# A three-layer gated graph network: the input added ahead of tanh, and the order of items and setup changed

## What was changed

The input x is added to kept (z times the last state, in SBUF), in the step in which tanh runs; before, it was added to the fresh part in PSUM, a step later. The result is then kept minus the fresh part. The order of the items is changed at the start, layer 3 follows three groups behind layer 1 instead of four, and the tables of steps for the first groups follow. State (1, 2) is bounced instead of turned. States that are used three items later (SOON: here (1, 0), (2, 0), (2, 14) and (2, 15)) are turned one step earlier, behind r's input part. Three of the first turnings of layer 1's inputs stand behind z's input part. In the steps that begin no item, the reset stands ahead of the new state. In the setup, n's input rows are scaled by ScalarE, the low halves of groups 0 and 1 are made by VectorE, and the gate constants are made earlier.

```diff
-ORDER = ([(1, 0), (1, 1), (1, 2), (1, 3), (2, 0), (2, 1), (1, 4), (2, 2), (3, 0), (1, 5), (2, 3), (3, 1)]
-         + [i for g in range(6, GROUPS) for i in ((1, g), (2, g - 2), (3, g - 4))]
-         + [(2, GROUPS - 2), (2, GROUPS - 1)] + [(3, g) for g in range(GROUPS - 4, GROUPS)])
+ORDER = ([(1, 0), (1, 1), (1, 2), (2, 0), (1, 3), (2, 1), (3, 0)]
+         + [i for g in range(4, GROUPS) for i in ((1, g), (2, g - 2), (3, g - 3))]
+         + [(2, GROUPS - 2), (2, GROUPS - 1)] + [(3, g) for g in range(GROUPS - 3, GROUPS)])
...
-BOUNCED_STATES = [(1, g) for g in range(3, GROUPS - 1)]
+BOUNCED_STATES = [(1, g) for g in range(2, GROUPS - 1)]
...
-NORM_A = steps_of({0: -1, 1: 0, 2: 0, 3: 1, 4: 3, 5: 4, 6: 6}, 8)
-NORM_B = steps_of({0: -1, 1: 0, 2: 0, 3: 1, 4: 4, 5: 5}, 7)
-NORM_LATE = (2, 3)
-TURN0 = {0: -1, 1: 0, 2: 1, 3: 2, 4: 4}
+NORM_A = steps_of({0: -1, 1: 0, 2: 1, 3: 2, 4: 4, 5: 5, 6: 6}, 8)
+NORM_B = steps_of({0: -1, 1: 0, 2: 1, 3: 3, 4: 5, 5: 6, 6: 7}, 7)
+TURN0 = {0: -1, 1: 0, 2: 1, 3: 3, 4: 6}
+TURN0_AT_END = (1, 2, 3)
+LOW_BY_VECTOR = (0, 1)
...
-TURN_USERS = sorted([(m, 1, (0, g)) for g, m in TURN0.items()] + [(AT[i] + 3, 0, i) for i in TURNED_STATES])
+SOON = [i for i in TURNED_STATES if AT[i[0] + 1, i[1]] - AT[i] == 3]
+TURN = {i: AT[i] + 2 if i in SOON else AT[i] + 3 for i in TURNED_STATES}
+TURN_USERS = sorted([(m, 3 if g in TURN0_AT_END else 2, (0, g)) for g, m in TURN0.items()]
+                    + [(m, 1 if i in SOON else 0, i) for i, m in TURN.items()])
...
             def step(m, back):
-                it, b1, _, b3 = back
+                it, b1, _, _ = back
                 if it is not None:
                     aggregate(it)
                     hidden_parts(it)
-                if b3 is not None and b3 in TURNED_STATES:
-                    turn(b3)
+                for what in at_step(TURN, m):
+                    if what not in SOON:
+                        turn(what)
                 if b1 is not None:
                     input_part_n(b1)
                 if it is not None:
                     input_part_r(it)
+                for what in at_step(TURN, m):
+                    if what in SOON:
+                        turn(what)
                 for g in at_step(TURN0, m):
-                    turn_first(g)
+                    if g not in TURN0_AT_END:
+                        turn_first(g)
                 if it is not None:
                     input_part_z(it)
+                for g in at_step(TURN0, m):
+                    if g in TURN0_AT_END:
+                        turn_first(g)
...
                 for g in at_step(NORM_A, m):
-                    if g not in NORM_LATE:
-                        normalise(g, (0, 1) if NORM_B[g] > m else range(GPG))
+                    normalise(g, (0, 1) if NORM_B[g] > m else range(GPG))
...
             normalise(0, range(GPG))
             nodes0_hi(0)
             scaled_input_rows(Z)
+            scaled_input_rows(NN)
             first_parts0_hi()
...
+            def nodes0_lo(g):
+                dve.wait_ge(s_nodes0_hi, g + 1)
+                dve.tensor_tensor(node0_part(g, 1), normed[:, g % NORM_SLOTS, :], node0_part(g, 0),
+                                  ALU.subtract).then_inc(s_nodes0, 1)
...
                     dve.wait_ge(s_with_x, g + 1)
                     wait_before(dve, s_store[g % SLOTS], g // SLOTS * 16)
-                    dve.scalar_tensor_tensor(out=result[:, g % SLOTS, :], in0=kept[:, n % 2, :], scalar=1.0 / H_SCALE,
-                                             in1=ps_n[n % 2][:, :], op0=ALU.mult, op1=ALU.add).then_inc(s_state, 1)
+                    dve.tensor_tensor(result[:, g % SLOTS, :], kept[:, n % 2, :], ps_n[n % 2][:, :],
+                                      ALU.subtract).then_inc(s_state, 1)
             def with_x(it):
                 _, g = it
-                bank = ps_n[AT[it] % 2]
-                dve.wait_ge(s_fresh, AT[it] + 1)
+                t = kept[:, AT[it] % 2, :]
+                dve.wait_ge(s_kept, AT[it] + 1)
                 dve.wait_ge(s_xt[g % SLOTS], (g // SLOTS + 1) * 16)
-                dve.tensor_tensor(bank[:, :], x_turned[:, g % SLOTS, :], bank[:, :], ALU.subtract).then_inc(s_with_x, 1)
+                dve.scalar_tensor_tensor(out=t, in0=t, scalar=1.0 / H_SCALE, in1=x_turned[:, g % SLOTS, :],
+                                         op0=ALU.mult, op1=ALU.add).then_inc(s_with_x, 1)
...
             def step(m, back):
-                it, b1, b2, b3 = back
-                if b2 is not None:
-                    if b2[0] == LAYERS:
-                        with_x(b2)
+                it, b1, b2, _ = back
+                if b2 is not None and it is not None:
                     new_state(b2)
                 if b1 is not None:
                     reset_part(b1)
+                if b2 is not None and it is None:
+                    new_state(b2)
                 if it is not None:
                     u_lo(it)
                 if m == 0:
                     weights_lo(NN)
                 for what in at_step(FLIP, m):
                     flip(what)
-                for g in at_step(STATS_A, m):
-                    norm_stats(g, range(2) if STATS_B[g] > m else range(GPG))
                 for g in at_step(STATS_B, m):
-                    if STATS_A[g] < m:
-                        norm_stats(g, range(2, GPG))
+                    norm_stats(g, range(2, GPG) if STATS_A[g] < m else range(GPG))
                     norm_moments(g)
                     if g in TURNED_FIRST:
                         mean_and_variance(g)
+                for g in at_step(STATS_A, m):
+                    if STATS_B[g] > m:
+                        norm_stats(g, range(2))
                 for g in at_step(ADJACENCY, m):
                     adjacency(g)
-                if b3 is not None and b3 in TURNED_STATES:
-                    turned_nodes(b3)
+                for what in at_step(TURN, m):
+                    if what not in SOON:
+                        turned_nodes(what)
                 if b1 is not None:
+                    if b1[0] == LAYERS:
+                        with_x(b1)
                     fresh_part(b1)
+                for what in at_step(TURN, m):
+                    if what in SOON:
+                        turned_nodes(what)
+                for g in at_step(NODES0_LO, m):
+                    if g in LOW_BY_VECTOR:
+                        nodes0_lo(g)
                 for g in at_step(TURN0, m):
                     parts0(g)
...
             for g in range(GATES):
                 input_top(g)
             weight_scales()
-            scaled_input_rows(R)
-            scaled_input_rows(NN)
             norm_moments(1)
             mean_and_variance(1)
+            scaled_input_rows(R)
+            gate_constants()
+            nodes0_lo(0)
             first_parts0_lo()
             weights_lo(R)
             weights_lo(Z)
-            gate_constants()
             each(step)
         @block.gpsimd
...
                 if b2 is not None and b2[0] < LAYERS:
                     state_lo(b2)
                 for g in at_step(NODES0_LO, m):
-                    nodes0_lo(g)
+                    if g not in LOW_BY_VECTOR:
+                        nodes0_lo(g)
                 for g in at_step(SHIFT, m):
                     scale_and_shift(g)
                 for g in at_step(STATE0, m):
...
             scale_and_shift(0)
             adjacency(0)
             scaled_hidden_rows(R)
-            nodes0_lo(0)
             scaled_hidden_rows(Z)
             scaled_hidden_rows(NN)
             scale_and_shift(1)
```

More of the change, by code:

```diff
@@ L58 @@
 STATS_A = steps_of({0: -1, 1: -1, 2: 0, 3: 1, 4: 2, 5: 3, 6: 4, 7: 5}, 11)
-STATS_B = steps_of({0: -1, 1: -1, 2: 0, 3: 1, 4: 2, 5: 3, 6: 4, 7: 5}, 10)
-SHIFT = steps_of({0: -1, 1: -1, 2: 0, 3: 1, 4: 2, 5: 3, 6: 5}, 9)
-ADJACENCY = steps_of({0: -1, 1: 0, 2: 1, 3: 2, 4: 4, 5: 7}, 3)
-NORM_A = steps_of({0: -1, 1: 0, 2: 0, 3: 1, 4: 3, 5: 4, 6: 6}, 8)
-NORM_B = steps_of({0: -1, 1: 0, 2: 0, 3: 1, 4: 4, 5: 5}, 7)
-NORM_LATE = (2, 3)
-NODES0_HI = steps_of({0: -1, 1: 0, 2: 1, 3: 2, 4: 4, 5: 5, 6: 7}, 6)
@@ L67 @@
-NODES0_LO = steps_of({0: -1, 1: 0, 2: 1, 3: 2, 4: 4, 5: 5}, 5)
-TURN0 = {0: -1, 1: 0, 2: 1, 3: 2, 4: 4}
-STATE0 = steps_of({0: -1, 1: 1, 2: 2, 3: 3, 4: 5}, 1)
+STATS_B = steps_of({0: -1, 1: -1, 2: 0, 3: 1, 4: 3, 5: 4, 6: 5, 7: 6}, 10)
+SHIFT = steps_of({0: -1, 1: -1, 2: 0, 3: 1, 4: 3, 5: 4, 6: 5}, 9)
+ADJACENCY = steps_of({0: -1, 1: 0, 2: 1, 3: 3, 4: 5}, 3)
+NORM_A = steps_of({0: -1, 1: 0, 2: 1, 3: 2, 4: 4, 5: 5, 6: 6}, 8)
+NORM_B = steps_of({0: -1, 1: 0, 2: 1, 3: 3, 4: 5, 5: 6, 6: 7}, 7)
+NODES0_HI = steps_of({0: -1, 1: 0, 2: 1, 3: 3, 4: 5, 5: 6}, 6)
@@ L70 @@
+NODES0_LO = steps_of({0: -1, 1: 0, 2: 1, 3: 3, 4: 5, 5: 6}, 5)
+STATE0 = steps_of({0: -1, 1: 1, 2: 2, 3: 4, 4: 7}, 1)
+TURN0 = {0: -1, 1: 0, 2: 1, 3: 3, 4: 6}
+TURN0_AT_END = (1, 2, 3)
+LOW_BY_VECTOR = (0, 1)
```

(14 more changed lines are left out.)

## What the kernel has to compute

```python
A = (adj != 0).astype(x.dtype)
h = maximum(layernorm(x), 0)
for i in range(3):
    m = einsum('bnd,de->bne', h, weight[i])
    aggr = einsum('bst,bsd->btd', A, m)
    gi = aggr @ w_ih.T + b_ih          # parts r, z, n
    gh = h @ w_hh.T + b_hh
    r = sigmoid(gi_r + gh_r)
    z = sigmoid(gi_z + gh_z)
    n = tanh(gi_n + r * gh_n)
    h = (1 - z) * n + z * h
return x + h
```

## Baseline

| what | before |
|---|---|
| time, median of three runs | 260.37 us |
| the profiled execution: its own time / span of the trace | 258.25 us / 256.4 us |
| TensorE busy (matmul) | 232.9 us, 91% of the span |
| VectorE busy | 213.3 us, 83% |
| ScalarE busy | 179.6 us, 70% |
| GpSimd busy | 162.2 us, 63% |
| TensorE busy from 10 to 50 us | 30.9 of 40 us |
| TensorE busy from 60 to 200 us | 137.1 of 140 us |
| TensorE busy from 245 us to the end | 3.04 us |
| granted TensorE clock | 1.00 in every stretch up to 245 us |

### Profiler output for the unedited kernel

How to read it: one execution, slowest core, us unless ns; L and a number is a source line. 1 busy time by engine, 2 the same in 40 slices (tenths; PEclk the granted TensorE clock), 3 DMA queues, 4 the chain that set the end, 5 groups by cost and what they waited for, 6 DMA issues and landing times.

```text
span 256.4 us, 4690 instructions
## 1 busy us (share of the span) xinstructions
PE 232.9 (91%) x1479; PEld 119.1 (46%) x1479; DVE 213.3 (83%) x429; ACT 179.6 (70%) x311; POOL 162.2 (63%) x177
## 2 busy tenths in 40 slices
PE   7677787999999999999999999999999999999951
PEld 3333353555444544545454554454454545545510
DVE  2985798799989898998989898979799685775773
ACT  2577759798878786969778687868584856746531
POOL 1965799699758587685958585858464553434230
PEclk9999999999999999999999999999999999999995
DMA  6823332117868575757566566464555626020112
GB/s 240 318 68 118 121 132 70 58 23 209 117 162 196 99 165 112 152 131 140 146 123 162 97 170 106 93 110 111 124 99 132 121 41 123 0 84 3 43 43 80
DMA packets 74281, 29.75 MB, mean 116 GB/s; under 512 B 52624, under 2 KB 64528, under 8 KB 74256
## 3 DMA queue, kind: packets, MB, share of 16 engines
q1 hardware_dynamic: 73968, 28.85, 47.7%
q10 hardware_dynamic: 288, 0.59, 0.6%
HBM read 19.21 MB, written 10.22 MB: 115 GB/s over the span
## 4 chain that ended last, share of the span: by engine, by line
DVE 46%; PE 31%; ACT 7%; issue 6%; POOL 6%; DMA 2%; DVEq 1%; POOLq 0%
DVE ps_n L673 9%; DVE flipped L717 8%; DVE u L659 5%; DVE state L684 5%; ACT ps_n L510 5%; DVE ps_n L698 4%; DVE result L690 4%; PE ps_n L322 3%; DVE ps_n L666 3%; PE ps_turn L419 3%; DVE stats L625 3%; PE ps_n L411 2%; PE ps_n L409 2%; PE ps_n L410 2%; PE ps_n L326 2%
## 5 line engine op out<-in xcount | busy, mean ns | idle before, releaser
L826 POOL TENSOR_TENSOR kept<-z_sb,state 128x512 f32<-128x512 f32 x48 | 61.0, 1270 | 72.4 <-ACT z_sb L496 66.3
L510 ACT ACTIVATE ps_n<-ps_n,w_hid_sb,back_scale 128x512 f32<-128x512 f32 x48 | 35.9, 748 | 54.1 <-PE ps_n L411 54.1
L673 DVE SCALAR_TENSOR_TENSOR ps_n<-z_sb,ps_n 128x512 f32<-128x512 f32 x48 | 33.2, 691 | 22.3 <-ACT ps_n L510 22.1
L496 ACT ACTIVATE z_sb<-ps_z,gate_bias,back_scale 128x512 f32<-128x512 f32 x48 | 37.2, 776 | 4.3 <-PE ps_z L326 4.3
L503 ACT ACTIVATE r_sb<-ps_r,gate_bias,back_scale 128x512 f32<-128x512 f32 x48 | 37.0, 770 | 1.1 <-PE ps_r L326 1.1
L832 POOL TENSOR_TENSOR parts<-state,parts 128x512 f16<-128x512 f32 x32 | 37.4, 1170 | 0.0
L666 DVE SCALAR_TENSOR_TENSOR ps_n<-ps_n,bhn_scaled,r_sb 128x512 f32<-128x512 f32 x48 | 36.0, 750 | 0.0
L659 DVE SCALAR_TENSOR_TENSOR u<-ps_u,u 128x512 f16<-128x512 f32 x48 | 32.6, 680 | 4.0 <-ACT u L516 4.0
L478 ACT ACTIVATE normed<-x_all,shift,inv_std 128x128 f32<-128x128 f32 x64 | 27.5, 492 | 8.6 <-POOL shift L806 8.5
L516 ACT ACTIVATE u<-ps_u 128x512 f16<-128x512 f32 x48 | 28.8, 599 | 0.4 <-PE ps_u L367 0.4
L366 PE MATMUL ps_u<-adj_one,nodes 128*128 128x128 f16 x192 | 26.6, 219 | 0.3 <-DVE nodes L704 0.3
(11 more groups left out here) (102 smaller groups left out, 534.8 us busy)
## 6 DMA issues: line engine op xcount, KB each, us to landing
bounce<-flipped SPq DMA_DIRECT2D x92, 64.0 KB, 1.8
x_all<-in_x_n SPq DMA_DIRECT2D x16, 256.0 KB, 3.2
adj_int<-in_adj SPq DMA_DIRECT2D x16, 256.0 KB, 3.3
x_turned<-in_x_f SPq DMA_DIRECT2D x16, 256.0 KB, 3.0
out_h<-result SPq DMA_DIRECT2D x16, 256.0 KB, 2.9
nodes<-bounce SPq DMA_DIRECT2D x48, 64.0 KB, 3.1
parts<-bounce SPq DMA_DIRECT2D x11, 256.0 KB, 3.0
w_in_sb<-in_w_in ACTq DMA_DIRECT2D x1, 384.0 KB, 4.4
```

The costliest lines, as they stand in the source:

```text
L496: act.activation(z_sb[:, n % 2, :], ps_z[n % 2][:, :], ACT.Sigmoid, bias=gate_bias[:, Z:Z + 1], scale=back_scale[:, Z:Z + 1]).then_inc(s_z, 1)
L510: act.activation(bank[:, :], bank[:, :], ACT.Tanh, bias=bias_ih[:, NN:NN + 1], scale=back_scale[:, NN:NN + 1]).then_inc(s_tanh, 1)
L673: dve.scalar_tensor_tensor(out=ps_n[n % 2][:, :], in0=z_sb[:, n % 2, :], scalar=1.0, in1=ps_n[n % 2][:, :], op0=ALU.subtract, op1=ALU.mult ...
L826: pool.tensor_tensor(kept[:, n % 2, :], z_sb[:, n % 2, :], state[:, layer - 1, g % SLOTS, :], ALU.mult).then_inc(s_kept, 1)
```

## Forecast, written ahead of the run

The prediction took the middle to be bound by TensorE, VectorE close behind, with gains at the two ends: -2.8 (start) - 1.2 (middle) - 2.1 (end) + 1.2 (states turned late) = -4.9 us, giving 255.5 us, between 252.3 and 259.0 us.

## On the chip

Run time went down by 4.5%.

The changed kernel takes 248.7 us (median) against 260.29 us before; the ratio is 0.9554, with a 95% interval of 0.9525 to 0.9583. Both profiled executions are shorter than the medians, 258.25 us before and 248.3 us after (spans 256.4 and 246.4 us), so the two traces hold 10.0 of the 11.6 us. One of the four executions of the changed kernel, a slow one, took 494.54 us, which no run here explains; the ratio is without it, and the other three have a median of 248.56 us.

What follows compares the result with a forecast made beforehand.

Steps and rivals of the forecast that it cites:

- Start: From 12 to 52 us: about a third of TensorE's 8.6 us of waits goes, mostly through turnings behind z; -2.8 us.
- Middle: Adding x ahead of tanh saves half of TensorE's waits for VectorE's result, 2.4 us over 160 us; -1.2 us.
- End: Last items: reset freed from addition and result, last addition off the final chain, -2.1 us; states turned late, +1.2 us.
- The way to the other side: Four states turned for use three items later stall TensorE 1.9 us each, adding 7.6 us: about 263.1 us; slower 0.13.

## Afterwards

### Why the prediction was wrong: right in direction, and the middle was priced at a quarter

I forecast 255.5 us (252.3 to 259.0), 4.9 us less than before; it took 248.7 us, 11.6 us less.

**The main cause.** Adding x to z times the last state ahead of tanh, instead of to the fresh part after tanh, is the largest part of the gain. With that edit alone the old kernel took 251.5 us beside 259.0 us, 7.5 us less; with that edit alone taken back, the changed kernel took 253.77 us, 5.1 us more. The rest of the change, without the new place of the addition, is what that last run holds: 5.3 us less than the 259.03 us of before. In the trace of the edit alone the 32 items in the middle took 144.15 us instead of 148.58 us, 4.4 us of the 5.05 us that the whole change won there. (The other 0.6 us is one turning of 0.45 us that falls outside the stretch in the new order, and one single step that is 0.18 us shorter. Of the 4.4 us, 0.35 us is one single result of before that came late for a reason that the trace doesn't name.) The other part of the edit's gain is at the end.

**The mechanism.** In every third item the fresh part, the addition of x and the result each read what the operation just ahead of it wrote. VectorE then started the addition 0.73 us after the fresh part and the result 0.83 us, in most items 0.90 us, after the addition; for an operation that doesn't read its predecessor's output it is 0.59 to 0.61 us. With the addition ahead of the fresh part, the three take as long one by one, but the result starts 1.62 and not 1.97 us after the conversion of the adjacency ahead of them in the queue. Of these 0.35 us, 0.25 us are the two steps between the three operations, now 0.60 and 0.71 us instead of 0.73 and 0.83. The other 0.10 us lies ahead of them: the fresh part started 0.10 us after tanh's end, 0.41 us after the conversion, and the addition, which doesn't need tanh, starts 0.31 us after it. That 0.35 us is what TensorE had been short of, 0.33 us in the early and 0.40 us in most later items of this kind: the result frees the bank for the next hidden part. With the addition put behind the fresh part, where the result still reads it at once, it was 1.90 us, and the kernel took 253.85 us, though its operations were those of the changed kernel. The Trainium skill, "VectorE: DVE Perf Modes", Rules for kernel authors, advises for chained operations to minimise their count and not the semaphores; here the count was the same and the order alone moved the time by about 5 us, from 248.7 to 253.85 us, so in this case the count isn't all that matters.

**What was predicted, step by step.**

- *Start: -2.8 us forecast, a third of TensorE's listed waits there; -3.5 us measured (0.67 us to the first item and 2.85 us over the next twelve).* The size was near, the reason only in part right, so the size was partly luck. I gave most of it to the turnings ahead of z. With these put back alone the next twelve items were 1.05 us longer; with the normalisation of two groups put back one step in ScalarE's queue 1.26 us longer, and this I hadn't seen, since TensorE's wait list named other producers; with the old setup and low halves 0.47 us longer. The sum is 2.78 us, and the addition has a part there too, 0.26 us when made alone and 0.57 us when taken back, so together they come to more than the 2.85 us and overlap. The new order of the items was not run alone, and how the 0.67 us to the first item came about is open.
- *Middle: -1.2 us forecast, -5.05 us measured. This is the step that failed, twice.* First, I priced TensorE's stalls by its listed waits, 1.2 us in 80 us. A stall costs about double what is listed. Matmuls overlap in the trace: in a full queue they start 0.22 us apart while each is shown as 0.38 us long, so the first 0.16 us of every stall is covered by the tail of the last matmul and counts as busy. TensorE's timeline before, at one such wait:

```profile
112.83 0.38 PE L326 MATMUL ps_z<-parts,w_lo 128*128 128x512 f16 x1
113.36 0.39 PE L322 MATMUL ps_n<-parts,w_hi 128*128 128x512 f16 x1 [0.16 <-DVE result L690]
113.59 0.38 PE L323 MATMUL ps_n<-parts,w_hi 128*128 128x512 f16 x1
```

  The starts of the first two are 0.53 us apart instead of 0.22: 0.31 us lost, 0.16 us listed. With the addition moved alone they are 0.22 us apart at the same place:

```profile
112.70 0.38 PE L326 MATMUL ps_z<-parts,w_lo 128*128 128x512 f16 x1
112.92 0.38 PE L322 MATMUL ps_n<-parts,w_hi 128*128 128x512 f16 x1
```

  Over items 12 to 30 the change won 2.25 us, where 1.2 us of waits had been listed. The run with the addition behind the fresh part makes it plainer: no wait listed from 80 to 160 us, and 0.19 to 0.27 us lost in every third item. The Trainium skill, "Perfetto Trace Analysis", Identifying the Most-Contended Engine, says that the busy share of matmuls is no good measure of how close a kernel is to its roofline, because matmuls are pipelined; the trace agrees, 78.78 of 80 us busy before and yet 2.7% of the time of those items to be won. Second, I halved even that, since VectorE had to do the addition anyway in a queue that was nearly full. Its work did stay, but what the queue lost were gaps and not work, 0.35 us in every third item, and the waits vanished altogether.
- *End: -2.1 us for the addition, the result and the reset, +1.2 us for the states turned late; measured -2.55 and +1.12 us.* Right. Of the +1.12 us, 0.45 us is the turning that moved in from the middle, and the addition takes off 0.40 us, as the kernel with the addition alone shows; what is left for the states turned late is about 1.07 us, near the forecast. The parts of the end don't add up one by one: the addition alone shortened the stretch behind the last aggregation by 2.2 us, the new order of the reset without it by 1.74 us (13.19 to 11.45), both together by 2.55 us, because each frees the same last reset: TensorE waited 2.6 us for it before, 1.7 us with the addition alone, 1.0 us with the new order of the reset, and 1.0 us with both.
- *The way to the other side: four states turned for use three items later, 1.9 us of stall each.* Such waits came, 3.0 us in four, the longest 1.6 us, and the other savings covered them.

**What is left over.** The medians are 11.6 us apart and the traces 10.0 us. The profiled execution of before was 2.0 us shorter than the median of its runs. Seven other runs of before took 258.04 us at a mean granted clock of 0.989 up to 260.21 us at 0.976; the timed runs of the changed kernel had 0.996 to 0.998. With the old setup in the changed kernel, the execution whose clock fell to 1.2 GHz at 14 us took 250.57 us and the others about 248.9 us. A setup that leaves TensorE less idle (busy 1.60 us from 11 to 13 us in the profile after, 1.00 before) may be behind the 1.6 us, but no run isolates it: in the old kernel with the addition alone TensorE was busy 1.00 us there too, and the clock fell to 0.50, while in the profile of before it stayed at 1.00.

### What to carry to other kernels

Price a stall of TensorE by the distance between the starts of its matmuls, against their distance in a full queue, and not by the idle time that a wait list names; a wait listed as 0.16 us here cost 0.31 us, and stalls that cost 0.19 to 0.27 us weren't listed at all. Where an engine is nearly full and another waits for the end of a chain of dependent operations on it, take an operation that doesn't need the chain's newest value ahead of the chain: the work stays the same, and gaps go, those between dependent neighbours and the one in which the chain waits for its start. In an in-order queue at the start, look at what stands ahead of the critical operation and waits for somebody else; the engine that shows the wait need not be the one that causes it.

### What the runs showed of the hardware that was not expected

VectorE on 128x512 tiles starts an operation in nearly every case 0.59 to 0.61 us after its predecessor when it neither reads that one's output nor waits for another engine, which is before the predecessor's 0.67 to 0.70 us are over (0.65 to 0.67 us behind the reset, which lasts 0.75 us), and 0.70 to 0.90 us after it (once 1.25) when it reads it. The longest of these, 0.82 to 0.90 us, came where the result read an addition just ahead of it, whether that addition wrote to PSUM or to SBUF. The granted clock of TensorE fell to 0.50 within the setup in two profiled executions that had the old setup, after microseconds with 0.09 to 0.63 us of matmuls each (0.40 and 0.60 in the old kernel with the addition alone, 0.63 and 0.09 in the changed kernel with the old setup); it stayed at 1.00 there in the profiles of before, with 0.55 and 0.45, and of the changed kernel, with 0.84 and 0.76.
